# Attention output on one Trainium2 core: softmax sums and values regrouped by DMA and divided in SBUF, in place of two rounds of TensorE transposes, and a weight load moved on the SP queue

## The chip, the cores and the metric

The kernel runs on one core of a Trainium2 chip. The metric is device time in microseconds (us), the median of three runs. Engines: PE (TensorE), DVE (VectorE), ACT (ScalarE), POOL (GpSimd), and SP (SyncE), which issues every DMA of this kernel on one queue.

## The reference

Two layers on x of shape (4, 512, 256), float32. The first is an attention block with a feed-forward block, the second a state-space (S5) block with a feed-forward block, both modulated by a condition vector. The part that the change touches:

```python
B, S, D = x.shape                       # 4, 512, 256
H, hd = 16, 16
xn = _modulate(_layernorm(x, ln1_w, ln1_b), shift_a, scale_a)
q = (xn @ wq + bq).reshape(B, S, H, hd).transpose(0, 2, 1, 3)
...
attn = jax.nn.softmax(jnp.einsum('bhqd,bhkd->bhqk', q, k) / math.sqrt(hd), axis=-1)
out = jnp.einsum('bhqk,bhkd->bhqd', attn, v)
out = out.transpose(0, 2, 1, 3).reshape(B, S, D)
x = residual + (out @ wo + bo)
```

## The kernel before

**Frames and steps.** Attention runs batch by batch in frames: "first" (b = 0), "middle" (b = 1 and 2, one loop body), "last" (b = 3) and a "tail" of seven steps. A full frame has 16 steps. The 16 heads form four quads of four heads. In a step PE computes scores for the row maxima of one piece (`scores_for_max`, four products 64x512), the scores of another piece six steps behind (LAG = 6) with the maxima already subtracted (`scores_less_max`, four products), and one step later the product of the exponentials with the values (`values`). These come in a fixed order in PE's program: two pairs of scores, a place for one **turn** (here called the slot), two more pairs, `values`, and then any second turn of the step. ACT takes the exponentials (L885), DVE the row maxima (L1069).

**Turns** are the other work of the frame, listed per step by `turns_of`: LT (transposes of the normalised next batch), Q, K and V (its projections), MX (a transpose of the row maxima, whose negatives go by two small DMAs into the query stack), OT, OB and WO. All turns share one PSUM bank, MISC: PE may begin a turn only when the turn before it has been read out (`misc_free`).

**The end of attention before.** `values` multiplies by VA, 16 value columns and 16 columns of ones per head, so that each head's 32 rows of the result hold 16 rows of weighted values and 16 copies of the sum. When a quad is done, ACT evicts the bank to OR (L920, two buffers). An OT turn transposes it by four PE transposes (L1325); DVE takes the reciprocal of the sums (L1048) and writes the quotients to OTK (L1050). When all four quads of a batch are there, two OB turns transpose back, four PE transposes each (L1329), ACT evicts to OF (L860), and two WO turns multiply OF by the output weight (eight matrix instructions each); DVE adds to x (L1056). For batch b these turns run partly in frame b (OT of quads 0 and 1, steps 11 and 15) and partly in frame b + 1 (OT of quads 2 and 3, steps 3 and 7; OB at steps 8 and 9; WO at steps 10 and 11). For the last batch the tail and the first feed-forward frame do this: steps 8 to 11 are the pieces ft = 1 to 4 of that frame.

**The feed-forward frames.** There are eight of them. Frame 0 follows the tail. For each of eight pieces ft PE computes `up(ft)`, then `down(ft - 2)`; up(0) and up(1) of frame 0 are already in the tail. ACT applies the nonlinearity twice (L947, L954), DVE takes the difference that `down` needs (L1076, the semaphore h_lo). At ft = 1 DVE takes the statistics of the next batch, at ft = 3 it forms its normalised form XH (L363), for which POOL must have made RSTD (L355, L357). In frame 0 POOL's order is: wait for all six of the small loads of the S5 layer (`s_s5raw`, issued at L482 to L485), add the output bias (L803), then RSTD. XH is transposed on PE at ft = 5.

**SP's queue** is a program in order, too. In a frame it issues the transfers of MX (L438) and the copies that build the query and key stacks (L416, L422), each behind its waits. After the tail it issues the load of w2 into WRAW (L480), then the six small loads, then the two weights of the second layer.

Of the kernel before, what the change touches and what calls it, by code (L numbers as in the profile page):

```python
# [25 lines left out]
P = 128  # L26
# [4 lines left out]
KT = D // P  # L31
# [28 lines left out]
def turns_of(kind):  # L60
# [12 lines left out]
    if not first:  # L73
        steps[3] += [("OT", -1, 2)]
# [5 lines left out]
    if not first:  # L80
        steps[7] += [("OT", -1, 3)]
        steps[8] += [("OB", -1, 0)]
        steps[9] += [("OB", -1, 1)]
        steps[10] += [("WO", -1, 0)]
        steps[11] += [("WO", -1, 1)]
    if not tail:
        steps[8] += [("MX", 0, 1)]
        steps[11] += [("OT", 0, 0)]
        steps[12] += [("MX", 0, 2)]
        steps[15] += [("OT", 0, 1)]  # L90
    if not (last or tail):
        steps[9] += [("V", 1, 0)]
        steps[10] += [("V", 1, 1)]
        steps[13] += [("Q", 1, 1)]
        steps[14] += [("K", 1, 1)]
    return steps
# [38 lines left out]
def cond_seq_kernel(nc, x, vecs, cond, wmod, bgate, wqkv, bv, wo, bo, w1_0, w2_0, b2_0,  # L135
                    b_st, b_sw, c_st, c_sw, w1_1, w2_1, b2_1, out):
    ctx = ExitStack()
    with ctx:
# [38 lines left out]
        RC = sb("RC", [P, 16])  # L177
# [14 lines left out]
        OTK = AO[:, 4096:5120].rearrange("p (t n) -> p t n", t=TT)  # L192
# [88 lines left out]
        rc_ready = sem("rc_ready")  # L281
# [114 lines left out]
        def _(sp):  # L396
# [43 lines left out]

            def frame(b, kind):
                turns = numbered(b, kind)
                for s in range(16):
                    for t, what, _, i in turns[s]:
                        if what == "MX":
                            negmax(i, t)
                    if kind == "first" and s in (2, 3):
# [31 lines left out]
            sp.wait_ge(ffn["w1_lo"], W_CHUNKS)  # L479
            sp.dma_start(WRAW[:, :], w2_0).then_inc(s_w2raw, 16)  # L480
# [17 lines left out]
        def _(pool):  # L498
# [37 lines left out]
            g.memset(VA[:, :, :, :, HD:2 * HD].rearrange("p o t h d -> p (o t h) d"), 1.0).then_inc(const_ready, 1)  # L536
# [9 lines left out]
            def va_fill(o):  # L546

                for tt in range(TT):
                    op = g.tensor_copy(VA[:, o, tt, :, 0:HD],
# [280 lines left out]
        def _(act):  # L830
# [5 lines left out]
            def turn(t, what, b, i):  # L836
# [21 lines left out]
                if what == "OB":  # L858
                    act.wait_ge(misc_full, t + 1)
                    a.activation(OF[:, i, :], at_bank, ACT.Copy).then_inc(misc_free, 1)  # L860
# [35 lines left out]
            def frame(b, kind):  # L896
                turns = numbered(b, kind)
                for s in range(16 if kind != "tail" else LAG + 1):
# [34 lines left out]
            def tail_hook(ft):  # L933

                for one in TAIL[LAG + 1 + ft] if ft < 5 else []:
# [64 lines left out]
        def _(dve):  # L1000
# [21 lines left out]
            def turn(t, what, b, i):  # L1022
# [22 lines left out]
                if what == "OT":  # L1045

                    o = at_bank.rearrange("p (t j c) -> p t j c", t=TT, j=4)
                    v.reciprocal(RC[:, :].rearrange("p (t j) -> p t j", t=TT), o[:, :, :, HD]).then_inc(rc_ready, 1)  # L1048
                    dve.wait_ge(rc_ready, QUADS * b + (i + 1))
                    v.tensor_tensor(OTK[:, :, 64 * i:64 * i + 64].rearrange("p t (j d) -> p t j d", j=4),  # L1050
                                    o[:, :, :, 0:HD],
                                    RC[:, :].rearrange("p (t j) -> p t j", t=TT).unsqueeze(3)
                                    .to_broadcast([P, TT, 4, HD]), ALU.mult).then_inc(misc_free, 1)
# [11 lines left out]
            def row_max(b, s, half):  # L1065
# [4 lines left out]
                             PS1[:, 2 * half:2 * half + 2, :], AX_X).then_inc(s1_free, 1)  # L1070

# [31 lines left out]
            def frame(b, kind):  # L1103
                turns = numbered(b, kind)
                for s in range(16 if kind != "tail" else LAG + 1):
# [43 lines left out]
            def tail_hook(ft):  # L1149

                for one in TAIL[LAG + 1 + ft] if ft < 5 else []:
                    turn(*one)
                if ft == 5:
# [96 lines left out]
        def _(pe):  # L1250
# [47 lines left out]
            def turn(t, what, b, i):  # L1298
# [23 lines left out]
                if what == "OT":  # L1322
                    pe.wait_ge(pv_evac, QUADS * b + (i + 1))
                    for qt in range(TT):
# [281 lines left out]
```

## Time and profile before

| | |
|---|---|
| median of 3 runs | 547.69 us (547.53 to 548.01) |
| the profiled execution, its time | 549.06 us |
| the profiled execution, its span | 546.3 us |
| PE busy | 496.1 us, 91% of the span |
| weight loads busy | 332.2 us, 61% |
| DVE busy | 388.5 us, 71% |
| ACT busy | 290.7 us, 53% |
| POOL busy | 168.5 us, 31% |
| chain that ended last | PE 70%, DVE 14%, ACT 7%, issue 4%, DMA 2%, POOL 1% |
| DMA | 31.38 MB, mean 57 GB/s |
| OT transposes L1325 | 64, mean 284 ns |
| OB transposes L1329 | 32, mean 285 ns |
| WO products | 64 matrix instructions, 15.7 us busy |

Matrix instructions overlap, so PE's busy time is longer than the time it adds. The span is the profile's, the time that of the same execution with what lies around it.

### The profile page before, as it was taken

The page shows a single profiled execution, that of the slowest core. Times are in us where ns is not written, and L with a number is a line of the kernel's source. Part 1 is how long each engine was busy: PE and PEld are TensorE (multiplying, and loading weights), DVE is VectorE, ACT ScalarE, POOL GpSimd, SP SyncE. Part 2 cuts the span into 40 slices and gives each one's busy share as a digit, 9 for nine tenths or more (in the row PEclk, how much of TensorE's full clock was granted, in tenths as well). Part 3 has the DMA queues.
Part 4 walks back from the last instruction along what each step waited for, and adds up shares of the span by engine and source line. Part 5 has one row for each costly group of instructions (what it writes and reads, how often), then busy time and mean ns, then how long its engine had stood idle before and what let it go on. Part 6 is the DMA issues. An engine that isn't in the chain of part 4 may idle for free.

```text
span 546.3 us, 9012 instructions
## 1 busy us (share of the span) xinstructions
PE 496.1 (91%) x3004; PEld 332.2 (61%) x3004; DVE 388.5 (71%) x615; ACT 290.7 (53%) x509; POOL 168.5 (31%) x355
## 2 busy tenths in 40 slices
PE   3677899899998999989988898899999979999996
PEld 3354444334533454334333797798988968898986
DVE  3288688978789867888874639869777997637443
ACT  2312567667576755777675545235444744253452
POOL 4135476301003100757810254223051253031200
PEclk9988899899999999999999899999999999999999
DMA  8946025332133432442010600000000000101011
GB/s 294 253 109 136 20 41 143 91 64 57 41 78 77 78 78 52 91 93 41 1 58 23 212 1 1 1 2 0 0 0 1 1 1 2 40 0 38 0 40 38
DMA packets 17248, 31.38 MB, mean 57 GB/s; under 512 B 1856, under 2 KB 7744, under 8 KB 16448
## 3 DMA queue, kind: packets, MB, share of 16 engines
q1 hardware_dynamic: 17216, 30.97, 22.5%
q8 instruction: 18, 0.29, 0.2%
q14 instruction: 14, 0.11, 0.1%
HBM read 11.83 MB, written 2.10 MB: 25 GB/s over the span
## 4 chain that ended last, share of the span: by engine, by line
PE 70%; DVE 14%; ACT 7%; issue 4%; DMA 2%; POOL 1%; SPq 0%; DVEq 0%; ACTq 0%; POOLq 0%
PE bank L1252 49%; PE banks L1252 16%; DVE STK L1076 3%; ACT PT L885 2%; DVE MX L1069 2%; PE banks L370 2%; DVE XN L378 1%; DVE STAT L345 1%; PE bank L1325 1%; DVE XH L363 1%; DMA PT<-in_wmod 1%; ACT STK L954 1%; ACT AO L920 1%; DMA STK<-STK 1%; DVE XN L376 1%
## 5 line engine op out<-in xcount | busy, mean ns | idle before, releaser
L1252 PE MATMUL bank<-STK 128*128 128x256 f32 (+1 forms) x1024 | 203.1, 329 | 10.9 <-ACT PT L885 8.6
L1252 PEld LDWEIGHTS bank<-STK 128*128 128x128 f32 (+1 forms) x1024 | 140.5, 190 | 87.9 <-ACT PT L885 64.4
L1069 DVE TENSOR_REDUCE MX<-banks 128x2 f32<-128x1024 f32 x128 | 154.7, 1221 | 21.6 <-PE banks L1252 20.8
L885 ACT ACTIVATE PT<-bank 128x512 f32<-128x512 f32 x256 | 139.1, 597 | 55.2 <-PE bank L1252 53.5
L1076 DVE TENSOR_TENSOR STK<-PT,STK 128x512 fp32r<-128x512 f32 (+1 forms) x68 | 57.6, 851 | 63.0 <-ACT STK L954 62.8
L1252 PE MATMUL banks<-XN,STK 128*128 128x512 f32 x384 | 101.5, 403 | 0.7 <-ACT STK L954 0.4
L1252 PE MATMUL banks<-STK 64*128 64x512 f32 x256 | 96.8, 472 | 1.8 <-DMA STK<-STK 1.4
L947 ACT ACTIVATE PT<-banks,VEC_SB 128x512 f32<-128x512 f32 x64 | 44.1, 689 | 98.4 <-PE banks L1252 95.7
L1252 PEld LDWEIGHTS banks<-XN,STK 128*128 128x128 f32 x384 | 68.7, 190 | 17.1 <-ACT STK L954 3.9
L1252 PE MATMUL bank<-PT,AO 128*32 128x512 f32 x512 | 68.8, 610 | 0.0
L355 POOL TENSOR_SCALAR VE<-MV 128x4 f32<-128x4 f32 x16 | 7.5, 468 | 148.9 <-DVE MV L349 148.9
L1252 PE MATMUL bank<-XN,WQ 128*128 128x512 f32 x144 | 39.7, 418 | 7.7 <-DVE XN L378 5.8
L954 ACT ACTIVATE STK<-banks,VEC_SB 128x512 fp32r<-128x512 f32 x64 | 43.7, 682 | 0.0
L1252 PEld LDWEIGHTS banks<-STK 64*128 64x128 f32 x256 | 39.2, 187 | 5.9 <-issue 2.6
L1252 PEld LDWEIGHTS bank<-XN,WQ 128*128 128x128 f32 x144 | 27.0, 197 | 18.4 <-issue 8.6
L542 POOL CAST STK<-STK 128x512 fp32r<-128x512 f32 x7 | 4.3, 614 | 92.1 <-DVE STK L1033 92.0
L1252 PEld LDWEIGHTS bank<-WQ,XN 128*128 128x128 f32 x192 | 25.2, 199 | 5.4 <-issue 3.3
L363 DVE TENSOR_SCALAR XH<-X,MV,RSTD 128x256 f32<-128x256 f32 (+1 forms) x64 | 25.6, 462 | 3.6 <-POOL RSTD L357 3.6
L803 POOL TENSOR_TENSOR X<-X,AO 128x1024 f32<-128x1024 f32 (+1 forms) x8 | 19.8, 2477 | 25.0 <-DMA AO<-in_c_sw 24.5
L1252 PE MATMUL bank<-WQ,XN 128*128 128x256 f32 (+1 forms) x192 | 27.3, 287 | 0.0
L852 ACT ACTIVATE STK<-bank,VEC_SB 128x512 fp32r<-128x512 f32 x16 | 11.0, 688 | 28.0 <-PE bank L1252 27.9
L378 DVE TENSOR_TENSOR XN<-XNF,XN 128x512 fp32r<-128x512 f32 x32 | 24.4, 762 | 1.1
(123 smaller groups left out, 509.5 us busy)
## 6 DMA issues: line engine op xcount, KB each, us to landing
STK<-STK SPq DMA_DIRECT2D x64, 256.0 KB, 4.2
PT<-in_wmod SPq DMA_DIRECT2D x1, 2560.0 KB, 12.4
X<-in_x SPq DMA_DIRECT2D x4, 512.0 KB, 13.3
WRAW<-in_w SPq DMA_DIRECT2D x2, 1024.0 KB, 6.5
PT<-in_w SPq DMA_DIRECT2D x2, 1024.0 KB, 8.2
out_y<-X SPq DMA_DIRECT2D x8, 256.0 KB, 2.2
WRAW<-in_wqkv SPq DMA_DIRECT2D x1, 768.0 KB, 6.9
PT<-in_wmod SPq DMA_DIRECT2D x1, 512.0 KB, 5.7
```

The source lines that it names most:

```text
L355: nc.gpsimd.tensor_scalar(VE[:, :], MV[:, :, 1], EPS, None, ALU.add).then_inc(ln_ve, 1)
L363: op = nc.vector.tensor_scalar(XH[:, tt, :], x_tile(b, tt), MV[:, tt, 0:1], RSTD[:, tt:tt + 1], ALU.subtract, ALU.mult)
L370: op = nc.tensor.transpose(into[:, tt * P:(tt + 1) * P], XH[:, tt, k * P:(k + 1) * P], IDENT[:, :])
L378: nc.vector.tensor_tensor(parts_(1, k), full[:, k, :], parts_(0, k).bitcast(F32), ALU.subtract).then_inc(ready, 1)
L803: g.tensor_tensor(x_batch(b), x_batch(b), bias.unsqueeze(1).to_broadcast([P, TT, D]), ALU.add).then_inc(x_bias, 1)
L852: a.activation(src[:, i, 0, :], at_bank, ACT.Identity, bias=vec(bias, i)).then_inc(src_hi, 1)
L885: a.activation(PTV[:, kt, j, :], bank[4 + j % 2], ACT.Exp, scale=SCALE).then_inc(exp_done, 1)
L947: a.activation(HF[:, ft % 2, :], bank[UP_BANK + ft % 2], func, bias=vec(b1, ft))
L954: a.activation(HH[:, ft, :], bank[UP_BANK + ft % 2], func, bias=vec(b1, ft)).then_inc(n["h_hi"], 1)
L1069: v.reduce_max(MX[:, (s // 4) % 2, :, (s // 2) % 2, 2 * (s % 2) + half], PS1[:, 2 * half:2 * half + 2, :], AX_X).then_inc(s1_free, 1)
L1076: return v.tensor_tensor(to, raw, hi.bitcast(F32), ALU.subtract)
L1252: return nc.tensor.matmul(out_, lhsT, rhs, start=start, stop=stop, skip_group_check=True)
```

## The change

- VA holds value and one in turn (column 0 a value, column 1 a one, ...), so the even rows of a quad's result are values and the odd rows sums.
- For each quad SP issues two transfers out of OR: four rows of sums, spread over 64 partitions of RCI (`regroup`, 64 pieces of 128 bytes), and the 64 even rows to NUM, which has the layout of OF. DVE takes the reciprocals of RCI (64x32), SP stores them to a small DRAM tensor (`store_recip`) and loads them from there into RB, each row of 512 repeated on 16 partitions (`spread_recip`). For each half of the heads DVE multiplies NUM by RB into OF (`normalise`, 128x512).
- OT and OB are gone: 24 rounds of four transposes, 16 reciprocals and 16 products from PSUM on DVE, 8 evictions on ACT. WO moves to steps 12 and 15 of the next frame; for the last batch both are at step 12, which is ft = 5 of the first feed-forward frame.
- ACT's eviction to OR waits for the transfers of the quad two before it.
- The load of w2 moves on SP from behind the tail to step 5 of the tail, ahead of the transfers of quad 3.

```diff
 def turns_of(kind):
...
-    if not first:
-        steps[3] += [("OT", -1, 2)]
...
-    if not first:
-        steps[7] += [("OT", -1, 3)]
-        steps[8] += [("OB", -1, 0)]
-        steps[9] += [("OB", -1, 1)]
-        steps[10] += [("WO", -1, 0)]
-        steps[11] += [("WO", -1, 1)]
     if not tail:
         steps[8] += [("MX", 0, 1)]
-        steps[11] += [("OT", 0, 0)]
         steps[12] += [("MX", 0, 2)]
-        steps[15] += [("OT", 0, 1)]
...
+    if not first:
+        steps[12] += [("WO", -1, 0)]
+        steps[12 if tail else 15] += [("WO", -1, 1)]
...
+            def regroup(b, q):
+                alone(sp, pv_evac, b * QUADS + (q + 1))
+                at = slice(64 * (q % 2), 64 * (q % 2) + 64)
+                sp.dma_start(RCI[:, q, :], OR[1:P:32, q % 2, :]).then_inc(sums_moved[q], 16)
+                sp.dma_start(NUM[at, q // 2, :], OR[0:P:2, q % 2, :]).then_inc(values_moved[q], 16)
+            def store_recip(b, q):
+                alone(sp, recip_ready, b * QUADS + (q + 1))
+                sp.dma_start(recip_rows[q, :, :], RC[:, q, :]).then_inc(recip_stored[q], 16)
+            def spread_recip(b, q):
+                at = slice(64 * (q % 2), 64 * (q % 2) + 64)
+                alone(sp, recip_stored[q], b * 16 + 16)
+                sp.dma_start(RB[at, q // 2, :], recip_rows[q, :, :].unsqueeze(1).to_broadcast([4, HD, S]))\
+                    .then_inc(recip_spread[q], 16)
...
+                    for at, what in ((11, regroup), (12, store_recip), (13, spread_recip)):
+                        ago = s - at
+                        if ago % 4 == 0 and -16 < ago <= 4:
+                            q, bb = (ago // 4) % 4, b - (1 if ago < 0 else 0)
+                            if (kind != "first" or ago >= 0) and (kind != "tail" or ago < 0):
+                                what(bb, q)
+                    if kind == "tail" and s == 5:
+                        sp.wait_ge(ffn["w1_lo"], W_CHUNKS)
+                        sp.dma_start(WRAW[:, :], w2_0).then_inc(s_w2raw, 16)
...
-            sp.wait_ge(ffn["w1_lo"], W_CHUNKS)
-            sp.dma_start(WRAW[:, :], w2_0).then_inc(s_w2raw, 16)
             sp.wait_ge(pv_done, 16 * B)
...
-            g.memset(VA[:, :, :, :, HD:2 * HD].rearrange("p o t h d -> p (o t h) d"), 1.0).then_inc(const_ready, 1)
+            g.memset(VA[:, :, :, :, 1:2 * HD:2].rearrange("p o t h d -> p (o t h) d"), 1.0).then_inc(const_ready, 1)
...
-                    op = g.tensor_copy(VA[:, o, tt, :, 0:HD],
+                    op = g.tensor_copy(VA[:, o, tt, :, 0:2 * HD:2],
...
+                        if kind != "first":
+                            act.wait_ge(sums_moved[(q + 2) % 4], 16 * b)
+                            act.wait_ge(values_moved[(q + 2) % 4], 16 * b)
                         a.activation(OR[:, q % 2, :], PV, ACT.Copy).then_inc(pv_evac, 1)
...
+            def recip(b, q):
+                dve.wait_ge(sums_moved[q], 16 * b + 16)
+                v.reciprocal(RC[:, q, :], RCI[:, q, :]).then_inc(recip_ready, 1)
+            def normalise(b, o):
+                for q in (2 * o, 2 * o + 1):
+                    dve.wait_ge(values_moved[q], 16 * b + 16)
+                    dve.wait_ge(recip_spread[q], 16 * b + 16)
+                v.tensor_tensor(OF[:, o, :], NUM[:, o, :], RB[:, o, :], ALU.mult).then_inc(of_ready, 1)
...
+                    if kind != "tail" and s == 12:
+                        recip(b, 0)
+                    if kind != "first" and s in (0, 4, 8):
+                        recip(b - 1, 1 + s // 4)
+                    if kind != "first" and s in (3, 11):
+                        normalise(b - 1, s // 8)
...
-                for one in TAIL[LAG + 1 + ft] if ft < 5 else []:
+                for one in TAIL[LAG + 1 + ft] if ft < 6 else []:
                     turn(*one)
+                if ft == 1:
+                    recip(B - 1, 3)
+                if ft == 4:
+                    normalise(B - 1, 1)
...
                 if what == "WO":
                     pe.wait_ge(s_rows, 80)
+                    pe.wait_ge(of_ready, KT * b + KT)
```

How the rows of the program move, at the three places of the prediction. SP's queue at the end of attention (WRAW is the buffer of w2, in_b to in_c the small loads, out of NEGMX come the transfers of MX, RCI and recip_rows are new). Before, from the last transfers of MX:

```order
L438 DMA STK<-NEGMX 2x8x128 x4
L480 DMA WRAW<-in_w_0 128x2048
L482 DMA AO<-in_b_0 128x256
L483 DMA AO<-in_b_1 128x256
L485 DMA AO<-in_b_st 128x256
L485 DMA AO<-in_b_sw 128x256
```

Now, from the reciprocals of quad 2 of the last batch:

```order
L451 DMA recip_rows<-RC 64x32
L457 DMA RB<-recip_rows 64x1x512
L474 DMA WRAW<-in_w_0 128x2048
L445 DMA RCI<-AO 64x1x32
L446 DMA AO<-AO 64x512
L451 DMA recip_rows<-RC 64x32
L457 DMA RB<-recip_rows 64x1x512
L508 DMA AO<-in_b_0 128x256
L509 DMA AO<-in_b_1 128x256
L511 DMA AO<-in_b_st 128x256
```

The load of w2 now stands behind the store and the spread of quad 2, and the small loads behind the whole round of quad 3.

PE in the first feed-forward frame, from the end of `values` (XN,STK are up products, STK 128x256 down products, IDENT transposes). Before:

```order
L1252 MATMUL bank<-PT,AO 32x512 x4
L1325 MATMUL bank<-IDENT,AO 128x128 x4
L1329 MATMUL bank<-IDENT,AO 128x128 x4
L1252 MATMUL banks_3<-XN,STK 128x512 x6
L1252 MATMUL bank<-STK 128x256 x12
L1329 MATMUL bank<-IDENT,AO 128x128 x4
L1252 MATMUL banks_3<-XN,STK 128x512 x6
L1252 MATMUL bank<-STK 128x256 x12
L1252 MATMUL bank<-WO,AO 128x256 x4
```

Now, the last rows ahead of the transposes of XH:

```order
L1291 MATMUL banks_3<-XN,STK 128x512 x6
L1291 MATMUL bank<-STK 128x256 x12
L1291 MATMUL banks_3<-XN,STK 128x512 x6
L1291 MATMUL bank<-STK 128x256 x12
L1291 MATMUL bank<-WO,AO 128x256 x8
L370 MATMUL banks_3<-IDENT,XH 128x128 x8
```

Both WO turns now stand together behind up(5) and down(3), with no transposes of the attention output ahead of them.

DVE there (STK<-PT,STK is the difference behind h_lo). Before, from the first of them:

```order
L1076 TENSOR_TENSOR STK<-PT,STK 128x512 x2
L345 BN_STATS STAT<-X 128x6 x4
L349 BN_AGGR MV<-STAT 128x2 x4
L1076 TENSOR_TENSOR STK<-PT,STK 128x512 x2
L1056 TENSOR_TENSOR X<-X,bank 128x512
L363 TENSOR_SCALAR XH<-X,MV,RSTD 128x256 x4
L1076 TENSOR_TENSOR STK<-PT,STK 128x512
```

Now:

```order
L1105 TENSOR_TENSOR STK<-PT,STK 128x512 x2
L1092 RECIPROCAL RC<-RCI 64x32
L345 BN_STATS STAT<-X 128x6 x4
L349 BN_AGGR MV<-STAT 128x2 x4
L1105 TENSOR_TENSOR STK<-PT,STK 128x512 x2
L363 TENSOR_SCALAR XH<-X,MV,RSTD 128x256 x4
L1105 TENSOR_TENSOR STK<-PT,STK 128x512
L1099 TENSOR_TENSOR AO<-AO,RB 128x512
```

The reciprocal of quad 3 follows the second difference, and the product that WO needs stands behind XH and one more difference.

## Rows read from the trace of the kernel before

**Rows 1.** PE in order of time, last frame: start us, us, engine line op out<-in xcount [idle before <-releaser].
```profile
229.00 0.49 PE L1252 MATMUL bank<-STK 64*128 64x512 f32 x1
...
230.18 0.50 PE L1252 MATMUL bank<-STK 64*128 64x512 f32 x1 [0.45 <-ACT PT L885]
...
232.10 0.49 PE L1252 MATMUL bank<-STK 64*128 64x512 f32 x1
...
235.29 0.50 PE L1252 MATMUL bank<-STK 64*128 64x512 f32 x1
```
**Rows 2.** PE in order of time, second middle frame, step 4.
```profile
176.59 0.27 PE L1320 MATMUL bank<-IDENT,MX 128*16 128x128 f32 x1 [1.05 <-DVE AO L1050]
```
**Rows 3.** DVE in order of time, the same step.
```profile
175.76 0.25 DVE L1048 RECIPROCAL RC<-bank 128x16 f32<-128x16 f32 x1
```
**Rows 4.** PE, second middle frame: the first products of steps 9, 10, 11 and 12.
```profile
192.91 0.49 PE L1252 MATMUL bank<-STK 64*128 64x512 f32 x1
...
197.62 0.50 PE L1252 MATMUL bank<-STK 64*128 64x512 f32 x1
...
203.68 0.50 PE L1252 MATMUL bank<-STK 64*128 64x512 f32 x1
...
208.71 0.50 PE L1252 MATMUL bank<-STK 64*128 64x512 f32 x1
```
**Rows 5.** PE, first frame: the first products of steps 9 and 10 (V in the slot).
```profile
70.20 0.50 PE L1252 MATMUL bank<-STK 64*128 64x512 f32 x1
...
74.15 0.50 PE L1252 MATMUL bank<-STK 64*128 64x512 f32 x1
```
**Rows 6.** PE in order of time, first feed-forward frame.
```profile
303.33 2.50 PE L1252 MATMUL banks<-XN,STK 128*128 128x512 f32 x6 [0.40 <-ACT STK L954]
...
311.08 1.89 PE L1252 MATMUL bank<-WO,AO 128*128 128x256 f32 x8
312.62 1.74 PE L1252 MATMUL banks<-XN,STK 128*128 128x512 f32 x6
...
320.17 1.03 PE L370 MATMUL banks<-IDENT,XH 128*128 128x128 f32 x8
...
329.92 4.73 PE L1252 MATMUL banks<-XN,STK 128*128 128x512 f32 x18
```
**Rows 7.** PE, last frame: the first products of steps 10 and 11 (WO in the slot).
```profile
254.20 0.49 PE L1252 MATMUL bank<-STK 64*128 64x512 f32 x1
...
258.51 0.50 PE L1252 MATMUL bank<-STK 64*128 64x512 f32 x1
```
**Rows 8.** DVE in order of time, from the tail into the first feed-forward frame.
```profile
291.75 0.69 DVE L1073 CAST STK<-WRAW 128x1024 fp32r<-128x1024 f32 x1
...
294.34 1.22 DVE L1076 TENSOR_TENSOR STK<-WRAW,STK 128x1024 fp32r<-128x1024 f32 x1
...
304.47 0.69 DVE L1076 TENSOR_TENSOR STK<-PT,STK 128x512 fp32r<-128x512 f32 x1 [0.46 <-ACT STK L954]
...
313.61 1.38 DVE L363 TENSOR_SCALAR XH<-X,MV,RSTD 128x256 f32<-128x256 f32 x4
```
**Rows 9.** DMA issues, page and tail: out<-in engine op xcount, KB each, us to landing.
```profile
out_y<-X SPq DMA_DIRECT2D x8, 256.0 KB, 2.2
...
WRAW<-in_w SPq DMA_DIRECT2D x1, 1024.0 KB, 4.9
```
**Rows 10.** SP's queue in order of time: the first small load.
```profile
300.10 0.33 SPq L482 DMA_DIRECT2D AO<-in_b  x1
```
**Rows 11.** POOL in order of time, first feed-forward frame.
```profile
306.88 2.38 POOL L803 TENSOR_TENSOR X<-X,AO 128x1024 f32<-128x1024 f32 x1 [24.47 <-DMA AO<-in_c_sw]
...
309.99 1.04 POOL L357 TENSOR_TENSOR RSTD<-VE,MINUS_HALF 128x4 f32<-128x4 f32 x1
```
**Rows 12.** Stretches: us, busy (x) of PE, PEld, DVE, ACT, POOL, PE clock, DMA share, GB/s.
```profile
300.00:302.00 2.00, 0.66 (x8) 0.42 (x4) 0.46 (x2) 1.88 (x2) 0.00 (x0) 1.00 0.20 58
...
304.00:306.00 2.00, 2.00 (x7) 1.63 (x6) 1.54 (x5) 1.05 (x3) 0.00 (x0) 0.50 0.89 317
```

More of the change, by code:

```diff
@@ L135, in cond_seq_kernel @@
 def cond_seq_kernel(nc, x, vecs, cond, wmod, bgate, wqkv, bv, wo, bo, w1_0, w2_0, b2_0,
-                    b_st, b_sw, c_st, c_sw, w1_1, w2_1, b2_1, out):
+                    b_st, b_sw, c_st, c_sw, w1_1, w2_1, b2_1, out, recip_rows):
     ctx = ExitStack()
@@ L176, in cond_seq_kernel @@
         NEGMX = sb("NEGMX", [16, QUADS, 2, P], F32R)
-        RC = sb("RC", [P, 16])
+        RCI = sb("RCI", [64, QUADS, 32])
+        RC = sb("RC", [64, QUADS, 32])
+        RB = sb("RB", [P, KT, S])
         ONE_ROW = sb("ONE_ROW", [P, 1])
@@ L191, in cond_seq_kernel @@
         OR = AO[:, 3072:4096].rearrange("p (s t) -> p s t", s=2)
-        OTK = AO[:, 4096:5120].rearrange("p (t n) -> p t n", t=TT)
+        NUM = AO[:, 4096:5120].rearrange("p (k t) -> p k t", k=KT)
         OF = AO[:, 5120:6144].rearrange("p (k t) -> p k t", k=KT)
@@ L280, in cond_seq_kernel @@
         va_ready = sem("va_ready")
-        rc_ready = sem("rc_ready")
+        sums_moved = [sem(f"sums_moved{q}") for q in range(QUADS)]
+        values_moved = [sem(f"values_moved{q}") for q in range(QUADS)]
+        recip_ready = sem("recip_ready")
+        recip_stored = [sem(f"recip_stored{q}") for q in range(QUADS)]
+        recip_spread = [sem(f"recip_spread{q}") for q in range(QUADS)]
+        of_ready = sem("of_ready")
         x_bias = sem("x_bias")
@@ L857, in turn @@
                     a.activation(NEGMX[:, i, 0, :], at_bank[0:16, 0:P], ACT.Copy, scale=-1.0).then_inc(mx_hi, 1)
-                if what == "OB":
-                    act.wait_ge(misc_full, t + 1)
-                    a.activation(OF[:, i, :], at_bank, ACT.Copy).then_inc(misc_free, 1)
             act.wait_ge(ab_ready, 1)
@@ L1044, in turn @@
                         .then_inc(misc_free, 1)
[L1045 to L1053, printed above, removed]
                 if what == "WO":
@@ L1149, in tail_hook @@
             def tail_hook(ft):
-                for one in TAIL[LAG + 1 + ft] if ft < 5 else []:
+                for one in TAIL[LAG + 1 + ft] if ft < 6 else []:
                     turn(*one)
+                if ft == 1:
+                    recip(B - 1, 3)
+                if ft == 4:
+                    normalise(B - 1, 1)
                 if ft == 5:
@@ L1321, in turn @@
                                              IDENT[:, :])
-                if what == "OT":
-                    pe.wait_ge(pv_evac, QUADS * b + (i + 1))
-                    for qt in range(TT):
-                        op = nc.tensor.transpose(at_bank[:, qt * P:(qt + 1) * P], OR[:, i % 2, qt * P:(qt + 1) * P],
-                                                 IDENT[:, :])
-                if what == "OB":
-                    for qt in range(TT):
-                        op = nc.tensor.transpose(at_bank[:, qt * P:(qt + 1) * P], OTK[:, qt, i * P:(i + 1) * P],
-                                                 IDENT[:, :])
                 if what == "WO":
                     pe.wait_ge(s_rows, 80)
+                    pe.wait_ge(of_ready, KT * b + KT)
                     for one in range(2):
@@ L1525, in ffn_frame @@
                     if isinstance(f, int) and f == 0:
-                        for one in TAIL[LAG + 1 + ft] if ft < 5 else []:
+                        for one in TAIL[LAG + 1 + ft] if ft < 6 else []:
                             turn(*one)
@@ L1602 @@
     out = nc.dram_tensor("out_y", (B, S, D), F32, kind="ExternalOutput").ap()
-    cond_seq_kernel(nc, *args, out)
+    recip_rows = nc.dram_tensor("recip_rows", (QUADS, 4, S), F32, kind="Internal").ap()
+    cond_seq_kernel(nc, *args, out, recip_rows)
     r = run_bass_kernel_spmd(nc, [arrays], core_ids=[0])
```

## The prediction, on record before the changed kernel ran

> **What bounds the kernel now.** I read three views, in this order: PE's instructions in order of time, what each wait there is put down to, then the same stretch of time on DVE, ACT, POOL and SP. A step below is the time from one first score product to the next. A step without a turn takes 232.10 - 229.00 = 3.1 us, though PE idles 0.45 us in it: the second pair of score products waits for ACT's exponential, which frees the bank [rows 1]. So a step has a floor that PE alone does not set, and what stands in the slot between the pairs is partly free: with a round of four transposes there the step takes 235.29 - 232.10 = 3.19 us [rows 1]. A round costs 0.1 us in the slot and its own 0.6 us (an estimate, four starts of one round) as a second turn behind the values. That splits the 24 removed rounds (96 transposes) into cheap and dear ones.
>
> **The attention frames, by steps.** A middle frame (two of four) changes so:
> - Step 4. MX stands 1.05 us behind DVE's product L1050 [rows 2], since one bank serves all turns. DVE had ended the maxima that MX reads when it began the reciprocal at 175.76 [rows 3], so MX moves from 176.59 to about 176.0: -0.6.
> - Step 7 loses a round from its slot: -0.1. At step 8 MX moves from second place into the slot of OB: -0.2 (MX lasts 0.27 [rows 2]).
> - Steps 9, 10 and 11 take 4.71, 6.06 and 5.03 us [rows 4]: OB with V, WO with V, WO with OT. V alone in the slot is measured in the first frame, 74.15 - 70.20 = 3.95 [rows 5], and a bare step is 3.1. Hence -0.75, -2.1 and -1.95.
> - Step 12 gains WO as a second turn, at WO's full 1.9 us [rows 6]: +1.9. Step 15 has WO in the slot, 258.51 - 254.20 = 4.3 us [rows 7], for OT's 3.2: +1.1.
> - DVE. Per quad the reciprocal (0.25 [rows 3]) and the product from PSUM go; a 64x32 reciprocal comes, between 0 and 0.25, taken as 0.2, and per two quads one 128x512 product of 0.69, the time of the like difference L1076 at 304.47 [rows 8]. At step 0 the reciprocal stands ahead of the statistics on which LT waits, and at step 13 Q waits for WO's addition: +0.3 together.
>
> Sum: -2.4 a middle frame, -4.8 for two. The first frame loses two rounds in slots: -0.2. The last has no V, Q, K or LT: steps 3, 7 and 8 give -0.4, step 10 (4.3 to 3.1) -1.2, step 11 -1.8, WO at 12 and 15 +1.9 and +1.1: -0.4, mostly a move. **Frames: -5.4.** Bounds: -4 if each new reciprocal also holds LT and MX up, -6.4 if the step floor falls a little with ACT's eight evictions gone.
>
> What hides the 64 new transfers: from a quad's eviction to its reciprocal lie about two steps, some 6 us, and from store to product over two more. The nearest landings are 2.2 us for a write to DRAM and 4.9 for a load of 1 MB [rows 9]; even with the latter at each place PE would hardly wait. On SP the stack copies and the row maxima's transfers now stand behind waits for DVE's reciprocal and for a store's landing; the copies are first read one to several steps later, so I price them at 0. If that cover went, a stack copy would be late by one landing per quad.
>
> **The end of attention.** Nothing hides quad 3 of the last batch. Its two OT and OB rounds on PE were free already: up(2) starts at 303.33, released by ACT's L954 [rows 6], whatever stands before it. Only the last round is saved, 0.4. The new chain, with before's clock times (the shift by -5.4 added afterwards):
> - The load of w2 now waits for the store and spread of quad 2. DVE can take that reciprocal where it took up w2, 291.75 [rows 8]. Store 2.2, issue of the spread 0.5 (estimate), load 4.9 [rows 9]: 299.6. The split of w2 takes 3.8 us (291.75 to 295.56 [rows 8]) and ends at 303.4. The first h_lo needs 0.6 more, and the second begins at 304.47 [rows 8]: the moved load is just hidden, with 0.4 us to spare.
> - The reciprocal of quad 3 stands behind the second h_lo, 304.47 + 0.6 [rows 8]: done 305.35. Store landed: 307.55. Spread issued: 308.1.
> - Behind the spread on SP stand the six small loads whose first issue was at 300.10 [rows 10]. They move by 8.0 us.
> - POOL waits for all six before its bias addition, at 306.88, and only then makes RSTD, done 309.99 + 1.04 = 311.03 [rows 11]. Now 314.9 and 319.05.
> - DVE's XH at 313.61 [rows 8] waits for RSTD, so its slack of 2.6 us is spent: 319.1. Behind XH on DVE stand h_lo and the new product: 1.3 + 0.6 + 0.7, so OF is ready at 321.7.
> - PE reaches WO at 320.17 - 2 x 1.54 - 0.4 = 316.7 (311.08 to 312.62 is one WO [rows 6]) and **stands 5.0 us**. Then WO, DVE's addition 0.7 with its hand-over, WO: 325.55. From there to the next frame's first product it took 329.92 - 320.17 = 9.75 [rows 6]: 335.3, **+5.4**.
>
> The store's landing is the unknown: it lies between SP's issue alone (about 0.4 us, an estimate from the spacing of loads) and the 4.9 us of the 1 MB load, and I take 2.2, the only write to DRAM in the trace. The low end takes 1.8 off; the high end adds 2.7 twice, less the 0.4 to spare, since quad 2's store holds up w2 and with it the second h_lo.
>
> **The clock.** While PE did 0.66 us of work in 2 us it kept 1.00, and in 304 to 306 it was granted 0.50, which is 1.2 of 2.4 GHz, and up(2) took 2.50 us, where up(4) at 312.62 took 1.74 [rows 6, 12]. PE's work in that stretch was transposes. The Trainium skill, "TensorE: Matmul & The Clock Gate", Part 4: PE-mode transpose, says that transposes do not count as PE busy in the way matmuls do; this row agrees, so by it their removal would change no clock. A stand of 5 us should bring such a stretch again, and here WO and what follows are on the path; the slow stretch ahead of the stand now lies in slack. Price: 0 to 1.6 us (up and down of one slow stretch, 0.8 each by up(2) [rows 6]); I take 1.2, as the stand is the longest of this part. [...]
>
> **Sum.** -5.4 + 5.4 + 1.2 = +1.2 us. The profiled execution took 549.06 (span 546.3), 1.4 above the median of 547.69; the differences carry over, so it would be 550.3 and the median **548.9 us**. About 0.2%, 1.1 us, is what a measurement tells from no change here.
>
> **Rivals.**
> - No slow stretch (chance 0.24): the stand falls so that PE has its full clock back when WO starts. For it: with PE at work for a third of 300 to 302 the clock was still 1.00 [rows 12], so it falls late, and the slow stretch may lie mostly within the stand. Against: the stand is longer than that stretch. Then +0.0: 547.7.
> - Not slower, rather faster (0.20): the store-and-spread round is quick. Place: SP's wait for the stored reciprocal of quad 3. Each microsecond less takes one off the stand of PE, down to 0.4 + 0.5 us for the round, so L803 starts at 313.1 and the end costs 3.6 + 0.6: net -1.2, 546.5; with frames at -6.4, 545.5. It decides from a landing of about 1 us.
> - The DRAM round is slow (0.16). Each extra microsecond of landing counts twice, at w2 (but for the 0.4 to spare) and at the six loads. For 3.2 us: 2 x 1.0 - 0.4 = +1.6, 550.5. For it: loads of 1 MB need 4.9 [rows 9]. Against: the eight stores of 256 KB need 2.2. The Trainium skill, "DMA: Bandwidth & Descriptors", Anatomy of one DMA, says that the receipt of a write, above all to HBM, makes most of a fixed cost of about 2 us and can be surprisingly long; the row agrees with the 2 us, and the long case is this rival.
> - My forecast, 0.40.
>
> **The numbers.** The forecast lies at 548 to 550, about three quarters of it over 548.8; the slow round is slower; the first rival is mostly no change; the quick one splits between faster and no change. Slower 0.48, same 0.33, faster 0.19. The range leaves out the extremes of the store's landing: 545.9 to 551.8.
>
> **What would show it.** Right: middle frames of about 60.7 us for 63.1, steps 9 and 10 near 3.95; DVE's XH in the first feed-forward frame waiting for POOL's RSTD, POOL for the load of in_c_sw, PE standing some 5 us ahead of the last WO, a clock of 0.50 around it; six loads issued 8 us later. Wrong: PE going into WO without a stand; a wait at step 12 for OF; landings of the store far from 2.2 us; steps 9 to 11 not shorter.

## The result, and the profile after

The changed kernel is slower: 554.51 us by the median of 6 runs (549.95 to 558.42) against 547.80 us (546.50 to 548.82) of the kernel before beside it, a ratio of 1.0111 (95% interval 1.006 to 1.0162). The forecast had the right sign and about a fifth of the size (+1.2 us; measured +6.7), and the median lies above its range. The runs of the changed kernel spread over 8 us, and they follow the mean granted clock: a span of 548.2 us at 0.984, 551.6 at 0.976, 555.7 at 0.963. The profiled run took 555.67 us, span 553.9, clock 0.967; that of before had 0.984. One run of the six, at the lowest clock, is left out of the ratio.

Busy time, share of the span and instructions of each engine, page of the changed kernel:

```profile
PE 492.9 (89%) x2908; PEld 325.7 (59%) x2908; DVE 385.6 (70%) x607; ACT 286.7 (52%) x501; POOL 169.0 (31%) x355
```

PE has fewer instructions and is still busy 492.9 us, for 496.1 before: part of its work ran at half clock. ACT's evictions of quads to OR, the first and the last two of the attention (in order of time: start us, us, engine line op out<-in), before:

```profile
78.24 0.60 ACT L920 ACTIVATE AO<-bank 128x512 f32<-128x512 f32 x1 [0.18 <-PE bank L1252]
...
285.23 0.60 ACT L920 ACTIVATE AO<-bank 128x512 f32<-128x512 f32 x1 [0.43 <-PE bank L1252]
...
300.10 0.60 ACT L920 ACTIVATE AO<-bank 128x512 f32<-128x512 f32 x1 [4.59 <-PE bank L1252]
```

and after:

```profile
76.84 0.60 ACT L946 ACTIVATE AO<-bank 128x512 f32<-128x512 f32 x1 [0.18 <-PE bank L1291]
...
281.60 0.60 ACT L946 ACTIVATE AO<-bank 128x512 f32<-128x512 f32 x1 [0.42 <-PE bank L1291]
...
298.91 0.60 ACT L946 ACTIVATE AO<-bank 128x512 f32<-128x512 f32 x1 [6.22 <-PE bank L1291]
```

From first to last it took 221.86 us and now takes 222.07. So the frames gave nothing, where 5.4 us were forecast. But the steps are as short as forecast. PE's first products of steps 9, 10, 11, 12 and 13 of the second middle frame, after (the first four answer to [rows 4]):

```profile
190.84 0.50 PE L1291 MATMUL bank<-STK 64*128 64x512 f32 x1
...
194.79 0.50 PE L1291 MATMUL bank<-STK 64*128 64x512 f32 x1
...
198.75 0.50 PE L1291 MATMUL bank<-STK 64*128 64x512 f32 x1
...
201.94 0.49 PE L1291 MATMUL bank<-STK 64*128 64x512 f32 x1
...
206.95 0.49 PE L1291 MATMUL bank<-STK 64*128 64x512 f32 x1
```

Steps 9, 10 and 11 take 3.95, 3.96 and 3.19 us (forecast 3.95, 3.95 and 3.1), step 12 with the first WO 5.01. The gain was given back elsewhere, and the windows say where (us, busy (x) of PE, PEld, DVE, ACT, POOL, PE clock, DMA share, GB/s). Before:

```profile
162.00:226.00 64.00, 60.48 (x366) 27.30 (x362) 52.41 (x69) 42.45 (x82) 13.36 (x29) 1.00 0.32 67
...
276.00:300.00 24.00, 20.37 (x105) 7.69 (x103) 13.79 (x28) 14.97 (x28) 2.56 (x2) 1.00 0.14 45
...
308.00:330.00 22.00, 22.00 (x147) 20.28 (x145) 10.67 (x17) 8.39 (x13) 10.72 (x11) 1.00 0.11 48
```

After:

```profile
162.00:226.00 64.00, 59.91 (x344) 25.84 (x336) 51.81 (x60) 41.42 (x79) 16.65 (x46) 0.95 0.41 86
...
276.00:300.00 24.00, 19.25 (x86) 7.59 (x86) 11.39 (x22) 13.57 (x25) 2.57 (x2) 0.86 0.19 63
...
308.00:330.00 22.00, 16.96 (x94) 14.50 (x94) 5.66 (x11) 6.51 (x10) 6.60 (x7) 0.92 0.38 134
```

In the second middle frame, in the tail and at the end of attention the clock was 1.00 and is now 0.95, 0.86 and 0.92. In the tail that costs 2.4 us: the last two evictions were 300.10 - 285.23 = 14.87 us apart and are 298.91 - 281.60 = 17.31.

The end of attention, all engines in order of time, after:

```profile
303.88 0.34 DVE L1092 RECIPROCAL RC<-RCI 64x32 f32<-64x32 f32 x1
...
304.24 0.48 SPq L451 DMA_DIRECT2D recip_rows<-RC  x1
...
305.93 0.57 SPq L457 DMA_DIRECT2D RB<-recip_rows  x1
...
306.54 0.45 SPq L508 DMA_DIRECT2D AO<-in_b  x1
...
312.97 2.40 POOL L829 TENSOR_TENSOR X<-X,AO 128x1024 f32<-128x1024 f32 x1 [33.98 <-DMA AO<-in_c_sw]
...
315.66 1.04 POOL L357 TENSOR_TENSOR RSTD<-VE,MINUS_HALF 128x4 f32<-128x4 f32 x1
316.81 1.38 DVE L363 TENSOR_SCALAR XH<-X,MV,RSTD 128x256 f32<-128x256 f32 x4 [6.57 <-POOL RSTD L357]
...
318.70 0.69 DVE L1099 TENSOR_TENSOR AO<-AO,RB 128x512 f32<-128x512 f32 x1
...
319.54 3.62 PE L1291 MATMUL bank<-WO,AO 128*128 128x256 f32 x8 [4.26 <-DVE AO L1099]
...
323.94 1.99 PE L1291 MATMUL bank<-WO,AO 128*128 128x256 f32 x8 [0.78 <-DVE X L1073]
...
335.87 4.76 PE L1291 MATMUL banks<-XN,STK 128*128 128x512 f32 x18
```

This is the chain that the prediction wrote down, link by link: store, spread, six loads behind them on SP, POOL's bias addition waiting for the last of them, RSTD, DVE's XH waiting 6.57 us for RSTD, the last product behind XH, PE standing 4.26 us ahead of WO. WO itself then runs at half clock, 3.62 us for 1.89 [rows 6]. From the last eviction to the next frame's first product it took 329.92 [rows 6] - 300.10 = 29.82 us and takes 335.87 - 298.91 = 36.96: +7.1, for a forecast of +5.4 and +1.2 of clock.

### The profile page after: what moved, and what is told of

It is laid out like the page before. It is cut to its first block, busy times and chain, and to the rows that moved or that the text cites. A ratio compares the mean times of both kernels' runs of the same rounds, so it can differ in the third digit from the quotient of the medians.

```text
span 553.9 us, 8894 instructions
## 1 busy us (share of the span) xinstructions
PE 492.9 (89%) x2908; PEld 325.7 (59%) x2908; DVE 385.6 (70%) x607; ACT 286.7 (52%) x501; POOL 169.0 (31%) x355
## 4 chain that ended last, share of the span: by engine, by line
PE 67%; DVE 14%; ACT 8%; issue 4%; DMA 3%; POOL 2%; SPq 1%; DVEq 0%; ACTq 0%; POOLq 0%
PE bank L1291 50%; PE banks L1291 15%; ACT PT L908 4%; DVE STK L1105 3%; DVE MX L1086 2%; PE banks L370 1%; DVE XH L363 1%; DVE XN L378 1%; DVE STAT L345 1%; ACT STK L980 1%; DMA PT<-in_wmod 1%; DVE XN L376 1%; ACT PT L973 1%; POOL RSTD L357 1%; DMA STK<-STK 1%
## 5 line engine op out<-in xcount | busy, mean ns | idle before, releaser
L1291 PE MATMUL bank<-STK 128*128 128x256 f32 (+1 forms) x1024 | 206.7, 332 | 20.0 <-ACT PT L908 17.6
L1291 PE MATMUL banks<-XN,STK 128*128 128x512 f32 x384 | 103.8, 410 | 3.8 <-ACT STK L980 3.4
L1291 PE MATMUL banks<-STK 64*128 64x512 f32 x256 | 99.7, 477 | 0.5 <-DMA STK<-STK 0.4
L1105 DVE TENSOR_TENSOR STK<-PT,STK 128x512 fp32r<-128x512 f32 (+1 forms) x68 | 55.9, 825 | 63.3 <-ACT STK L980 63.1
L1291 PEld LDWEIGHTS banks<-XN,STK 128*128 128x128 f32 x384 | 70.2, 194 | 22.0 <-issue 6.4
L1291 PE MATMUL bank<-PT,AO 128*32 128x512 f32 x512 | 70.6, 624 | 0.0
L1291 PE MATMUL bank<-WQ,XN 128*128 128x256 f32 (+1 forms) x192 | 26.1, 279 | 0.1
```

Source lines behind the costliest of these rows:

```text
L1105: return v.tensor_tensor(to, raw, hi.bitcast(F32), ALU.subtract)
L1291: return nc.tensor.matmul(out_, lhsT, rhs, start=start, stop=stop, skip_group_check=True)
```

## The experiments

Three theories. A: the removed transposes, and work in general, had kept TensorE's clock up in stretches that are now thin. B: half-clock stretches come by chance of position, whatever the transposes. C: the cost is the end chain alone, the small loads behind the last quad's round. All times below are medians, beside the kernel before on the same chip (547.95 to 548.51 us by the batch).

### after_again

No edit.

> The changed kernel once more, unedited: a second profile, and its time beside the kernel before on the same chip. Theory A (the removed transposes had kept TensorE busy enough for the full clock) and theory B (the slow stretches follow the stands of TensorE, the tail's above all, and chance): the time lies between 550 and 558 us again and goes with the mean granted clock. Under A the half-clock stretches beyond those of the kernel before lie in the middle frames' steps that lost transposes (steps 2 to 4, 7 to 11) and in the tail; under B they lie behind the tail's stand and nowhere in the frames twice in the same place. Theory C (the end chain by itself): they may lie anywhere, and the stand ahead of WO is 4 to 5 us whatever the clock.

Measured: 555.29 us, ratio 1.0115 (1.0084 to 1.0145), median clock 0.9685 for 0.986 of before beside it. In its profile the clock is below 1.00 in the same windows as in the first: 0.95 in 162 to 226, 0.86 in 276 to 300, 0.92 in 308 to 330. The same places twice is not what chance alone gives.

### loads_first, loads_first_again: the loads ahead of the round

```diff
     (SP, tail)   regroup(b, 3)
+                 sp.wait_ge(pv_done, 16 * B)
+                 six small loads
                  store_recip(b, 3); spread_recip(b, 3)
-    (behind the tail) the same wait and six loads
```

> The six small loads (b2 and the four state matrices) are issued right behind the last quad's regrouping, ahead of the store and spread of its reciprocals; nothing else differs. Theory C: GpSimd's bias add and RSTD come 4 us or more earlier, VectorE's XH no longer waits for RSTD, TensorE's stand ahead of WO falls from 5.0 us to under 1.5, and the kernel is 3 to 5 us faster than the changed kernel, 549 to 551 us by the median. Theory B adds that with the stand the half-clock stretch at WO goes too (2 us more, so 547.5 to 549). Theory A: the stand goes, but half-clock stretches stay in the frames and the spread of the runs with them: 549 to 555.

> loads_first once more, unedited, as the base of the three beside it. All theories: 545 to 550 us with the half-clock stretches of its first profile again: in the second middle frame behind the stand for XH in step 2, in steps 4 to 6 of the tail and behind the 3.4 us stand of the first feed-forward frame.

Measured: 547.9 and 548.3 us, ratios 0.9975 (0.9944 to 1.0005) and 0.9997 (0.9965 to 1.0028), median clock 0.975 in both. In the profiles PE goes into the first WO without a stand. So the place of the six loads was worth some 7 us, and without it the change makes no difference that can be measured. The clock came back by over a third, and the runs still spread (542.5 to 551.0). In the first profile the tail's half-clock stretch stayed (0.80 between the last two evictions, 17.32 us); in the second it was missing (14.88), against what was expected: which of the thin stretches lose the clock does hang on chance. That in the second middle frame came in both.

### pool_order: the loads left late, POOL's order changed

```diff
     (POOL, first feed-forward frame)
+    ln_rstd_pool(pool, norm_next(f, with_s5))
     pool.wait_ge(s_s5raw, 16 * 6)
     output_bias(f, layer)
-    ln_rstd_pool(pool, norm_next(f, with_s5))
```

> The changed kernel, with GpSimd taking the next frame's RSTD ahead of its wait for the six small loads in the first feed-forward frame, and the bias add behind it; the loads stay where the change has them. Theory C as the prediction told it (loads late, bias add late, RSTD behind it, XH, then TensorE's WO): the stand ahead of WO falls from 4.3 us to under 1.5, eviction to the next frame from 36.9 us to 30 to 32, and the kernel is 4 to 7 us faster than the changed kernel, 548 to 551 us, as with loads_first. If the loads themselves hold something up (the queue, the DMA engines), it stays at 554 to 556.

Measured: 548.69 us, ratio 1.0019 (0.9998 to 1.004). POOL, DVE and PE in order of time:

```profile
303.98 1.49 POOL L357 TENSOR_TENSOR RSTD<-VE,MINUS_HALF 128x4 f32<-128x4 f32 x1
...
310.22 2.68 POOL L829 TENSOR_TENSOR X<-X,AO 128x1024 f32<-128x1024 f32 x1 [4.75 <-DMA AO<-in_c_sw]
310.57 2.89 DVE L1100 TENSOR_TENSOR AO<-AO,RB 128x512 f32<-128x512 f32 x1
...
313.60 1.96 PE L1292 MATMUL bank<-WO,AO 128*128 128x256 f32 x8 [0.73 <-DVE AO L1100]
```

POOL still waits for in_c_sw, and nobody waits for RSTD any more; PE's stand is 0.73 us. It comes of DVE's product L1100, which took 2.89 us beside POOL's late addition, for 0.69 in the changed kernel. So the late loads cost about 1 us in themselves: from the last eviction to the next frame it takes 328.28 - 296.50 = 31.78 us, and 327.12 - 296.30 = 30.82 in loads_first_again. What cost the rest was RSTD queued behind the instruction that waits for them. That is theory C's chain, shown from two ends.

### transposes_back, matmuls_back, rounds_back: work in the old places

```diff
     (PE, behind values of steps 3, 7, 8, 9, 11, 15)
+    pe.wait_ge(misc_free, turns so far)
+    4 x nc.tensor.transpose(MISC[...], WO[...], IDENT)   # matmuls_back: one mm(MISC, WQV[...], WQV[...])
```

rounds_back is the same on loads_first, without the places in the feed-forward frame.

> The changed kernel with four transposes of a constant tile, read by nobody, put where each round of transposes stood before (steps 3, 7, 8, 9, 11 and 15). Theory A: the mean granted clock of the runs returns to that of the kernel before (0.98 or more) with a spread under 2 us; the slots cost up to 5 us again, so 550 to 554 us, with no half-clock stretch in the middle frames. Theory B: the clock stays at 0.96 to 0.98 with a spread of several us, and the slots' cost comes on top: 555 to 560 us.

> The same, with one ordinary matmul of a 128x512 tile in each of these places in place of four transposes. If transposes do not count as work for the clock but matmuls do, this kernel has the clock of the kernel before (0.98 or more, spread under 2 us, 550 to 554 us) and the one with transposes does not; if either kind counts (theory A) the two agree within 1.5 us; theory B: both 555 to 560 us with several us of spread.

> loads_first with the rounds of four transposes back in the places of the attention frames and in tail step 3, none in the feed-forward frame: the late loads are out of the way, so its clock against that of loads_first (0.975 by the median) and of the kernel before (0.985) tells whether the removed rounds themselves had held the clock. If they had: a mean clock of 0.983 or more, and 551 to 554 us, of which 5 to 6 us are the slots' price. If the half-clock stretches of the frames came with chance of position alone: a clock of 0.975 with 554 to 557 us.

Measured: transposes_back 561.27 us, clock 0.9805; matmuls_back 561.29, clock 0.9735; rounds_back 556.61, clock 0.985, where the kernel before beside it had 0.983 and loads_first 0.975. The times came out longer than expected: rounds_back takes 305.21 - 76.57 = 228.64 us from first to last eviction, against 216.38 of warm_transposes below, for 21 rounds behind the values: some 0.6 us each, as the prediction had it for a second turn. The clock is the point. rounds_back has that of before by the median, so the rounds bring it back even behind the values, where before they stood mostly in the slot; its time lies in the range that was written for chance. Its windows (from one eviction to the next, second middle frame and tail):

```profile
154.31:171.71 17.40, 15.36 (x83) 6.06 (x83) 15.00 (x26) 10.11 (x20) 5.47 (x8) 0.92 0.37 78
290.11:305.21 15.10, 12.98 (x68) 5.52 (x68) 2.98 (x7) 8.46 (x15) 0.00 (x0) 1.00 0.25 88
```

The tail is at 1.00 and a piece of the middle frame is not, so one profile says it less sharply than the median. All three kernels with rounds have the tail at 1.00, and transposes_back has this piece of the middle frame at 1.00, too (154.31 to 170.55, 16.24 us; matmuls_back 152.99 to 170.06, 17.07 us at 0.93). Of the five profiles with neither rounds nor fills two have the tail at 1.00 and none has the middle frame. transposes_back and matmuls_back keep the late loads and lose clock there as the changed kernel does, so their means tell less.

### warm_tail, warm_transposes, warm_matmuls: work only where PE stands

On loads_first:

```diff
     scores(b, s, 0, has_p1, has_p2)
+    n = {"middle": {0: 2, 1: 3, 2: 8}, "tail": {0: 2, 1: 4, 2: 4, 3: 4, 4: 6, 5: 4}}[kind][s]
+    pe.wait_ge(misc_free, turns so far)
+    n x nc.tensor.transpose(MISC[...], WO[...], IDENT)
     ...
     (first feed-forward frame, ahead of up(2))
+    20 x the same
```

warm_tail leaves the middle frames out; warm_matmuls has one 128x512 matmul for two transposes.

> loads_first with transposes of a constant tile, read by nobody, put where TensorE stands in the tail anyway: 2 to 6 of them between the two pairs of scores of tail steps 0 to 5 (stands of 0.4 to 1.1 us), 20 in the stand of 3.4 us ahead of the first feed-forward frame's third up-projection. Theory A (TensorE's clock falls for want of work, and transposes count as work): the stretch from the third eviction to the last is 15.0 to 15.3 us instead of 17.3, and the half-clock stretch of the first feed-forward frame goes: 3 to 4 us faster than loads_first. Theory B (they fall by chance of position, or transposes do not count): the half-clock stretches stay, and the time is that of loads_first or up to 2 us longer where the transposes stand in the way.

> warm_tail, and in the middle frames too: 2, 3 and 8 transposes between the pairs of scores of steps 0, 1 and 2, where TensorE stands 0.3, 0.5 and 1.15 us. Theory A: no half-clock stretch in steps 2 to 4 of the middle frames, eviction to eviction 14.4 us or less there in both frames (17.0 and 15.5 in the changed kernel), 2 to 4 us faster than warm_tail, 540 to 543 us. Theory B: as warm_tail or slower.

> warm_transposes with one ordinary matmul of 128x512 for each two transposes in the same places. If only ordinary matmuls count as work for the clock, this kernel loses the half-clock stretches and warm_transposes keeps them: 3 us or more apart. If both count, the two agree within 1.5 us.

Measured: 544.80 us (0.9931, 0.9903 to 0.9959), 543.21 us (0.9892, 0.9854 to 0.9930; runs from 542.0 to 543.9) and 543.02 us (0.9895, 0.9856 to 0.9933). Median clock 0.984, 0.991 and 0.989. The second middle frame's two stretches and the tail's, warm_transposes:

```profile
151.58:167.23 15.65, 15.38 (x92) 6.93 (x94) 13.84 (x25) 10.01 (x19) 5.49 (x8) 1.00 0.41 86
167.23:182.05 14.82, 13.88 (x83) 5.87 (x83) 13.06 (x17) 11.15 (x22) 0.61 (x1) 1.00 0.43 91
279.01:293.88 14.87, 14.41 (x79) 6.71 (x80) 2.63 (x6) 8.33 (x15) 0.00 (x0) 1.00 0.26 90
```

and two of them with matmuls:

```profile
150.91:166.57 15.66, 15.59 (x86) 6.62 (x88) 13.84 (x25) 10.01 (x19) 5.50 (x8) 1.00 0.41 86
278.33:293.20 14.87, 14.63 (x72) 6.31 (x72) 2.69 (x6) 8.35 (x15) 0.00 (x0) 1.00 0.26 90
```

17.01 us (after: 152.16 to 169.17) became 15.65 and 17.31 became 14.87, although PE does more. Against what was expected (14.4 us or less in both middle frames), 15.65 is what these steps take at the full clock. So TensorE's clock fell for want of work there, and work that nobody reads, put where PE stands anyway, gives about 5 us (loads_first 547.9 and 548.3). Transposes did it as well as matmuls, to 0.2 us by the medians. These two are also faster than both kernels, by 1.1% against the kernel before.

### after_warm, before_warm: both kernels at the full clock

after_warm is the changed kernel with the late loads, the same fills and 30 transposes ahead of the first WO of the feed-forward frame; before_warm is the kernel before with the fills of the middle frames and the tail alone.

> The changed kernel with the loads where the change has them, and the transposes of warm_transposes, and 30 more in the stand ahead of the first WO of the first feed-forward frame. It keeps the late loads and takes the half-clock stretches away, so it is the price of the loads' place at the full clock, against warm_transposes (543.2): the prediction's term of 5.4 us gives 548 to 549.5 us; if the 7.4 us between the changed kernel and loads_first are a stand alone, 550.5.

> The kernel before with the same transposes between the pairs of scores of the middle frames' steps 0 to 2 and of the tail's steps 0 to 5, none in the feed-forward frame. Theory A for both kernels: its half-clock stretches in the middle frames go, its median falls by 1 to 3 us to 545 to 547 us, and warm_transposes stays 2 to 4 us below it: that is what the change is worth with the late loads and the clock out of the way. If the kernel before had no clock to win there: 548, the change then worth 5 us.

Measured: 550.27 us (1.0054, 1.0033 to 1.0075) and 546.43 us (0.9981, 0.9967 to 0.9995). Between 90 and 300 us both profiles have a clock of 1.00. ACT's first and last eviction, the first products of steps 2 and 3 of the second middle frame and the wait of MX behind them, the first WO and the transposes of XH in the first feed-forward frame, and the next frame's first product, after_warm:

```profile
77.38 0.60 ACT L946 ACTIVATE AO<-bank 128x512 f32<-128x512 f32 x1 [0.18 <-PE bank L1291]
...
161.91 0.49 PE L1291 MATMUL bank<-STK 64*128 64x512 f32 x1
...
166.98 0.49 PE L1291 MATMUL bank<-STK 64*128 64x512 f32 x1
...
171.98 0.28 PE L1359 MATMUL bank<-IDENT,MX 128*16 128x128 f32 x1 [0.94 <-DVE MX L1086]
...
293.76 0.60 ACT L946 ACTIVATE AO<-bank 128x512 f32<-128x512 f32 x1 [4.59 <-PE bank L1291]
...
314.90 1.96 PE L1291 MATMUL bank<-WO,AO 128*128 128x256 f32 x8 [2.91 <-DVE AO L1099]
...
319.48 1.04 PE L370 MATMUL banks<-IDENT,XH 128*128 128x128 f32 x8
...
329.58 4.76 PE L1291 MATMUL banks<-XN,STK 128*128 128x512 f32 x18
```

before_warm:

```profile
76.73 0.60 ACT L920 ACTIVATE AO<-bank 128x512 f32<-128x512 f32 x1 [0.18 <-PE bank L1252]
...
297.71 0.60 ACT L920 ACTIVATE AO<-bank 128x512 f32<-128x512 f32 x1 [4.59 <-PE bank L1252]
...
325.98 4.73 PE L1252 MATMUL banks<-XN,STK 128*128 128x512 f32 x18
```

and the same two steps in the kernel before, at 1.00 as well:

```profile
166.04 0.49 PE L1252 MATMUL bank<-STK 64*128 64x512 f32 x1
...
170.90 0.50 PE L1252 MATMUL bank<-STK 64*128 64x512 f32 x1
```

At the full clock the attention takes 216.38 us for 220.98: the change gains 4.6 there, or 4.3 without what the fills cost the tail of before_warm (15.15 us between its last two evictions, 14.87 in the kernel before). From the last eviction on it takes 35.82 us for 28.27. after_warm is 7.1 us slower than warm_transposes, so nearly all that the loads' place costs is the stand, as the second expectation had it, and not clock. before_warm was faster than the kernel before by 1.5 us, after_warm than the changed kernel by 4 to 5 (554.51 and 555.29): both had clock to win, the changed one about three times as much. So A and C both hold, and B only for which of the thin stretches lose the clock in a run. The load of w2 in its old place was not tried by itself: DVE splits w2 ahead of the last quad's reciprocal, so it has to be loaded ahead of it.

## Why the prediction was wrong, point by point

| part of the profiles | before | after | forecast | measured |
|---|---|---|---|---|
| first to last eviction | 221.86 | 222.07 | -5.4 | +0.2 |
| last eviction to the next frame | 29.82 | 36.96 | +5.4, clock +1.2 | +7.1 |
| from there to the end of the span | 216.4 | 218.0 | 0 | +1.6 |
| up to the first eviction | 78.24 | 76.84 | 0 | -1.4 |

- **The attention frames: the steps right, the clock not priced.** Of the 5.6 us between -5.4 and +0.2, about 0.8 is size: at the full clock the gain is 4.6. A middle frame, from eviction to eviction at step 11, takes 196.12 - 135.10 = 61.02 us in after_warm and 199.51 - 136.39 = 63.12 in before_warm, -2.1 for a forecast of -2.4. Step 4 came as forecast: from the first product of step 3 to MX it takes 171.98 - 166.98 = 5.00 us, for 176.59 [rows 2] - 170.90 = 5.69, and the 0.94 us that MX still waits are for DVE's row maxima. What is missing lies mostly in DVE's term, +0.3 for two places: step 2, where LT waits, lasts 166.98 - 161.91 = 5.07 us for 170.90 - 166.04 = 4.86, and step 13, from 204.20 to 208.42, 4.22 for 3.91. The other 4.8 us are the clock: the changed kernel spends 222.07 - 216.38 = 5.7 us on half-clock stretches there, the kernel before 0.9.
- **The end of attention: the chain right, its total by luck.** The chain was forecast link by link and is there; pool_order and loads_first take it out, and 6 to 7 us go. Its two halves are each off by 1 us. Up to the first WO it took 319.54 - 298.91 = 20.63 us, for 321.7 - 300.10 = 21.6: the store landed in 305.93 - 304.24 = 1.7 us, for 2.2, and the stand is 4.26 us, for 5.0. From there on, at the full clock, it takes 329.58 - 314.90 = 14.68 us (after_warm), for 335.3 - 321.7 = 13.6: the two WO turns with DVE's addition between them last 319.48 - 314.90 = 4.58 us, for 3.85. Together 35.3 us, and the forecast was 29.82 + 5.4 = 35.2, because the two misses cancel. (after_warm itself has 35.82, since its store of quad 3 took 301.71 - 299.32 = 2.4 us.)
- **The clock: the failed step is that it was priced at the stand alone, and at nothing in the frames.** Behind the stand it cost 335.87 - 319.54 = 16.33 us less 14.68, so 1.65, for 1.2 and an upper bound of 1.6. In the frames it cost the 4.8 us above, for none. The prediction took from [rows 12] that transposes had not held the clock, since it was 0.50 while PE's work was mostly transposes. The row did not show that: PE was busy only 0.66 us of the 2 from 300 to 302, so it is as well a clock that fell behind a thin stretch. With rounds_back and the fills the removed rounds turn out, by the medians, to be work that had held it: of the fall of the median clock from 0.986 to 0.9685 loads_first, without the stand, keeps 0.011, and rounds_back, with the rounds back, none.
- **The rule quoted.** The Trainium skill, "TensorE: Matmul & The Clock Gate", Part 4: PE-mode transpose, says that transposes do not count as PE busy in the way that matmuls do. Here, with 128x128 transposes of fp32, the runs differ from it: warm_transposes kept the clock at 0.991 and warm_matmuls at 0.989, 543.21 and 543.02 us; the measurement decides. In these kernels matmuls stand around the transposes; no run has transposes alone. The same page of the Trainium skill, under "Why this matters for your kernels", warns against idle gaps of PE between bursts of matmuls; WO behind the 4.26 us stand fits that, and the frames lost the clock behind gaps of 0.5 to 1.2 us.
- **The rivals.** The quick round (a landing of about 1 us) and the slow one (3.2 us) are both out at 1.7 us; no slow stretch is out by WO's 3.62 us. The section of the Trainium skill that the prediction names for a fixed cost of about 2 us is on transfers that GpSimd issues; here SP issues the store. No rival held the case that came: the shorter frames lose the clock.
- **The rest of the frame.** The 64 new transfers stayed hidden, as forecast, and w2 came in time, but by luck: its split ended 1.6 us behind the last eviction (299.31 + 1.22 = 300.53), for 3.3 forecast, because the tail's half-clock stretch had put that eviction off by 2.4 us. With the tail at 1.00, in after_warm, it ended 4.1 us behind it (296.61 + 1.22 = 297.83), and the first h_lo, at 297.75, came 0.8 us later than ACT allowed (296.26 + 0.68). The load is not quite hidden.
- **The last 1.6 us** are a half-clock stretch at the change of layers, where the code is the same; after_warm and before_warm both have it (218.1 and 217.9 us for this part). So the kernel before has it in some executions too, and it is no part of the change. Nor are the 1.4 us up to the first eviction: before_warm, the same as the kernel before up to there, has it at 76.73 us.

What stays open: why the thin steps 0 to 3 of the middle frames lose the clock in one frame and not in the other of the same code. After, PE stood 1.15 us ahead of LT and then ran the values of step 2 at half clock:

```profile
164.88 0.66 PE L370 MATMUL bank<-IDENT,XH 128*128 128x128 f32 x4 [1.15 <-DVE XH L363]
...
167.16 1.93 PE L1291 MATMUL bank<-PT,AO 128*32 128x512 f32 x8
```

Before, the same stand in the same step left it full:

```profile
168.11 0.66 PE L370 MATMUL bank<-IDENT,XH 128*128 128x128 f32 x4 [1.15 <-DVE XH L363]
...
169.91 1.07 PE L1252 MATMUL bank<-PT,AO 128*32 128x512 f32 x8
```

## What to carry to other kernels

Taking work off an engine that is not the limit of a step may cost its clock: price a removed piece with the stands that are left around it, not only with its own duration, and compare the granted clock by stage before and after. Where thin stretches cannot be filled with useful work, a few products that nobody reads, in places where TensorE waits anyway, bring the clock back; here they gave 5 us of 548. And where a queue's transfers move later, look at what is queued behind the instruction that waits for them: here the loads' lateness cost about 1 us in itself, and an unrelated RSTD behind that wait some 6.

## What was not expected of the hardware

- Transposes of fp32 in PE's stands held TensorE's clock as matmuls did (543.21 and 543.02 us, clock 0.991 and 0.989).
- Stands far shorter than the one that was feared cost clock: a tail with PE standing 0.7 to 1.1 us per step took 17.3 us between its last two evictions, at a clock of 0.80, in three of the five profiles that had neither the rounds nor fills there, and 14.9 us at 1.00 in the two others and in all four with fills.
- A store of 8 KB to DRAM landed in 1.7 us (the median of the 16; 2.4 for one in after_warm), the 256 KB stores in 2.2 [rows 9].
- A 128x512 instruction of DVE that met POOL's 128x1024 bias addition took 2.89 us in pool_order (at 310.57) and 2.92 in loads_first_again (at 303.69, POOL's from 303.67), for 0.69 alone.
